# Operand rows in another order, more and shorter operand loads, and three reorderings in an attention and mixture-of-experts kernel

**Trace summary.** How to read it: one execution, slowest core, us unless ns; L and a number is a source line. 1 busy time by engine, 2 the same in 40 slices (tenths; PEclk the granted TensorE clock), 3 DMA queues, 4 the chain that set the end, 5 groups by cost and what they waited for, 6 DMA issues and landing times. The chain is left out here.

```text
span 685.4 us, 12274 instructions
## 1 busy us (share of the span) xinstructions
PE 534.0 (78%) x3190; PEld 350.4 (51%) x3191; DVE 348.3 (51%) x1001; ACT 272.1 (40%) x665; POOL 273.7 (40%) x332
## 2 busy tenths in 40 slices
PE   3755288888899999859405999089999999999950
PEld 2323155555555666534103777056767776767640
DVE  2315367877777888620671344024444444444388
ACT  2534066756666666625202333023333333333310
POOL 6416024556345333440036777713333333333400
PEclk9886599999999999979856999679999999999995
DMA  5498865654536520037014443323333233333298
GB/s 187 122 253 217 230 172 148 181 144 123 148 107 180 124 55 9 5 115 225 0 41 149 154 157 123 108 62 101 104 95 105 94 100 99 103 97 99 80 390 297
DMA packets 51846, 90.89 MB, mean 133 GB/s; under 512 B 11889, under 2 KB 41841, under 8 KB 49841
## 3 DMA queue, kind: packets, MB, share of 16 engines
q1 hardware_dynamic: 42813, 63.34, 33.1%
q0 software_dynamic: 8992, 27.05, 10.8%
HBM read 54.40 MB, written 32.28 MB: 126 GB/s over the span
## 5 line engine op out<-in xcount | busy, mean ns | idle before, releaser
L1348 PE MATMUL f_up_ps<-w_up,f_x_t 128*128 (+1 forms) x412 | 144.0, 472 | 0.5 <-ACT f_x_t L1379 0.5
L1287 POOL DMA_INDIRECT token_y<-f_y,f_y_rows x71 | 68.2, 961 | 131.8 <-DVE f_y L1422 128.7
L1403 DVE TENSOR_TENSOR f_act<-f_up_ps,f_gated 128x176 f32<-128x176 f32 x103 | 35.2, 342 | 101.8 <-ACT f_gated L1386 101.7
L777 DVE TENSOR_REDUCE row_max<-score_ps 128x8 f32<-128x512 f32 x128 | 84.3, 681 | 0.8
L656 ACT ACTIVATE probs<-shift_ps 128x512 f32<-128x512 f32 x128 | 73.0, 596 | 28.6 <-PE shift_ps L495 27.2
L1348 PEld LDWEIGHTS f_up_ps<-w_up,f_x_t 128*128 128x128 f32 x412 | 71.2, 193 | 25.7 <-issue 1.6
L1386 ACT ACTIVATE f_gated<-f_up_ps 128x176 f32<-128x176 f32 x103 | 32.7, 318 | 98.5 <-PE f_up_ps L1348 98.5
L1311 PE MATMUL f_xt_ps<-ident,f_x_in 128*128 128x128 f32 x190 | 37.2, 278 | 41.7 <-DMA f_x_in<-xn_all 21.7
L1367 PE MATMUL f_y_ps<-w_down,f_act_t 88*128 (+1 forms) x206 | 64.0, 392 | 5.9 <-issue 5.7
L1368 PE MATMUL f_y_ps<-w_down,f_act_t 88*128 (+1 forms) x206 | 61.7, 381 | 0.0
L1263 POOL DMA_INDIRECT sorted_x<-xn_all,row x56 | 53.8, 962 | 19.5 <-issue 16.2
(11 more groups left out here) (153 smaller groups left out, 863.1 us busy)
## 6 DMA issues: line engine op xcount, KB each, us to landing
q_op<-q_dram SPq DMA_DIRECT2D x48, 256.0 KB
f_x_in<-sorted_x SPq DMA_DIRECT2D x71, 128.5 KB, 2.0
f_chosen<-token_y POOLq DMA_DIRECT2D x8, 1024.0 KB, 14.7
q_dram<-q_parts SPq DMA_DIRECT2D x24, 256.0 KB, 4.2
k_op<-k_dram SPq DMA_DIRECT2D x48, 128.0 KB
x_sb<-in_x SPq DMA_DIRECT2D x8, 512.0 KB, 7.4
xn_all<-in_ctx_t SPq DMA_DIRECT2D x8, 512.0 KB, 5.9
out<-x_sb SPq DMA_DIRECT2D x16, 256.0 KB, 5.6
```

Of the source, the lines that this page charges most:

```text
L777: nc.vector.reduce_max(row_max[:, p % 2, 8 * u:8 * u + 8], score_ps[u % 2][:].rearrange("p (n t) -> p n t", t=SEQ), AX.X).then_inc(max_rea ...
L1287: nc.gpsimd.indirect_dma_start(io.token_y, bass.IndirectOffsetOnAxis(ap=y_rows[k % WAYS][:], axis=0), y_sb[k % WAYS][:], None).then_inc(y_ ...
L1348: last = nc.tensor.matmul(up_ps[b][:], x_t[b][:, h], w_up[:, h, e, :], start=(h == 0), stop=(h == HALVES - 1))
```

**Timings so far.**

| what | value |
|---|---|
| median of three runs | 686.78 us |
| the profiled execution | 687.19 us, span 685.4 us |
| TensorE busy | 534.0 us (78%) |
| VectorE, ScalarE, GpSimd busy | 348.3, 272.1, 273.7 us |
| first score product of the loop | at 58.57 us |
| TensorE busy from 110 to 150 us | 35.63 us of 40 |
| TensorE busy from 200 to 250 us | 46.89 us of 50 |

**Computes.**

```python
def _L0_xattn_ref(q, k, v, Wq, Wk, Wv, Wfc, bfc):   # 32 heads, 8 groups, head size 8
    qh = (q @ Wq.T).reshape(N, S_, HEADS, HEAD_DIM).transpose(0, 2, 1, 3)
    kh = (k @ Wk.T).reshape(N, S_, GROUPS, HEAD_DIM).transpose(0, 2, 1, 3)
    vh = (v @ Wv.T).reshape(N, S_, GROUPS, HEAD_DIM).transpose(0, 2, 1, 3)
    kh = jnp.repeat(kh, GROUP_HEADS, axis=1)
    vh = jnp.repeat(vh, GROUP_HEADS, axis=1)
    score = jnp.einsum('bhqd,bhkd->bhqk', qh, kh) / math.sqrt(HEAD_DIM)
    out = jnp.einsum('bhqk,bhkd->bhqd', jax.nn.softmax(score, axis=-1), vh)
    return out.transpose(0, 2, 1, 3).reshape(N, S_, EMBED) @ Wfc.T + bfc
...
x = x + _L0_xattn_ref(_layernorm(x), ctx_2048, ctx_2048, Wq, Wk, Wv, Wfc, bfc)
x = x + _L0_ffn_ref(_layernorm(x), gate_w, w1, w2, sw1, sw2, sw3)   # 8 experts, top 2, and a shared one
```

**Patch.** Four things change. The rows of an operand are ordered with the pair of parts outermost, so that a set of 16 rows stands on 16 adjacent partitions where it stood on every eighth; the parts of the pairs change places between query and key, and the scratch in DRAM has the chunk outermost. The operands are loaded in runs of 4 KB of a row, the three query parts of the first three pairs in one go: 25 issues a chunk where there were 14 (and one more, or two, for the constant rows of the first three chunks). In the prologue x and context loads are issued ahead of the stores and operand loads. In the loop, TensorE issues the heads' transposes of tile k - 3 ahead of the last shifted product, and ScalarE copies them between the last two exponentials of that pass, where it did so at the start of the next pass.

```diff
-Q_PART = (0, 0, 0, 1, 1, 2)
-K_PART = (0, 1, 2, 0, 1, 0)
+Q_PART = (0, 1, 2, 0, 1, 0)
+K_PART = (0, 0, 0, 1, 1, 2)
...
+RUN = 4 * CHUNK
+LOADS = 16 * (3 * 4 + len(K_PART) * 2 + 1)
...
+ROWS = 2 * HEAD_DIM
...
-                    for op, of, part in ((k_op[b], io.k_dram, K_PART[n]), (q_op[b], io.q_dram, Q_PART[n])):
-                        sp.dma_start(op[n::HEAD_DIM].rearrange("p h i n -> p (h i n)"),
-                                     of[part, c:c + 1].rearrange("c a (d h) n -> (c a d) (h n)", d=HEAD_DIM)
-                                     ).then_inc(qkv_in[b], 16)
+                def load(op, of, first, part, count):
+                    rows = of[c, part:part + count].rearrange("t a (d h) n -> (t a d) (h n)", d=HEAD_DIM)
+                    into = op[ROWS * first:ROWS * (first + count)].rearrange("p h i n -> p (h i n)")
+                    for n in range(0, into.shape[1], RUN):
+                        sp.dma_start(into[:, n:n + RUN], rows[:, n:n + RUN]).then_inc(qkv_in[b], 16)
...
+                        load(q_op[b], io.q_dram, 0, 0, 3)
+                    elif quarter == 1:
+                        load(k_op[b], io.k_dram, 0, 0, 1)
+                        load(k_op[b], io.k_dram, 1, 0, 1)
+                        load(k_op[b], io.k_dram, 2, 0, 1)
...
+                    elif quarter == 2:
+                        load(q_op[b], io.q_dram, 3, 0, 2)
+                    else:
+                        load(k_op[b], io.k_dram, 3, 1, 1)
+                        load(k_op[b], io.k_dram, 4, 1, 1)
+                        load(k_op[b], io.k_dram, 5, 2, 1)
+                        load(q_op[b], io.q_dram, 5, 0, 1)
...
+            load_x(3)
+            sp.dma_start(w_out[:], io.wfc).then_inc(out_weights_in, 16)
+            load_context(2)
             store_queries(0)
             store_keys(0)
-            load_operands(0, range(HEAD_DIM))
-            load_context(2)
-            load_x(3)
-            sp.dma_start(w_out[:], io.wfc).then_inc(out_weights_in, 16)
+            load_operands(0, range(CHUNK_TILES))
             load_x(4)
+            load_context(3)
             store_queries(1)
             store_keys(1)
-            load_operands(1, range(HEAD_DIM))
-            load_context(3)
+            load_operands(1, range(CHUNK_TILES))
+            load_x(5)
             store_queries(2)
             store_keys(2)
-            load_x(5)
...
                 if b_on:
                     shifted(k - 2, 2)
                     values(k - 2, 0)
-                    shifted(k - 2, 3)
                 if c_on:
                     to_features(k - 3)
+                if b_on:
+                    shifted(k - 2, 3)
...
-                if d_on:
-                    copy_heads(k - 4)
...
                 if b_on:
-                    exponentials(k - 2, (2, 3))
+                    exponentials(k - 2, (2,))
+                if c_on:
+                    copy_heads(k - 3)
+                if b_on:
+                    exponentials(k - 2, (3,))
```

More of the change, by code:

```diff
@@ L25 @@
 EPS = 1e-5
-Q_PART = (0, 0, 0, 1, 1, 2)
-K_PART = (0, 1, 2, 0, 1, 0)
+Q_PART = (0, 1, 2, 0, 1, 0)
+K_PART = (0, 0, 0, 1, 1, 2)
 UNITS = 4
 BUFFERS, MAX_ROW = 3, len(Q_PART)
-LOADS = 16 * (2 * len(Q_PART) + 2)
+RUN = 4 * CHUNK
+LOADS = 16 * (3 * 4 + len(K_PART) * 2 + 1)
 HP = HEADS // 2
@@ L223, in store_queries @@
                 for t in range(3):
-                    sp.dma_start(io.q_dram[t, c:c + 1].rearrange("c a p n -> p (c a) n"),
+                    sp.dma_start(io.q_dram[c:c + 1, t].rearrange("c a p n -> p (c a) n"),
                                  q_parts[:, c % 2, t].rearrange("p (a i) h q -> p a (i h q)", a=2)
@@ L230, in store_keys, with load_operands @@
                 for t in range(3):
-                    sp.dma_start(io.k_dram[t, c:c + 1].rearrange("c a p n -> p (c a) n"),
+                    sp.dma_start(io.k_dram[c:c + 1, t].rearrange("c a p n -> p (c a) n"),
                                  k_parts[:, t, 0:2 * CHUNK].rearrange("p (a n) -> p a n", a=2)
                                  ).then_inc(k_stored, 16)
-            def load_operands(c, pieces):
+            def load_operands(c, quarters):
                 b = c % BUFFERS
[L238 to L244, removed]
+                def load(op, of, first, part, count):
[3 more added lines that the diff above has]
+                        sp.dma_start(into[:, n:n + RUN], rows[:, n:n + RUN]).then_inc(qkv_in[b], 16)
+                for quarter in quarters:
+                    if quarter == 0:
+                        sp.wait_ge(q_stored[c % 2], STORED * (c // 2 + 1))
+                        sp.wait_ge(k_stored, STORED * (c + 1))
+                        if c >= BUFFERS:
+                            sp.wait_ge(shifted_done, UNITS * CHUNK_TILES * (c - BUFFERS + 1))
+                        load(q_op[b], io.q_dram, 0, 0, 3)
[3 more added lines that the diff above has]
+                        load(k_op[b], io.k_dram, 2, 0, 1)
@@ L245, in load_operands @@
                         if c < BUFFERS:
-                            sp.dma_start(k_op[b][n::HEAD_DIM].rearrange("p g i n -> p (g i n)"), io.k_rest
+                            sp.dma_start(k_op[b][ROWS * MAX_ROW:].rearrange("p g i n -> p (g i n)"), io.k_rest
                                          ).then_inc(rest_in[b], 16)
-                            unused = q_op[b][n::HEAD_DIM]
+                            unused = q_op[b][ROWS * MAX_ROW:]
                         else:
-                            unused = q_op[b][n::SEQ]
+                            unused = q_op[b][ROWS * MAX_ROW::HEAD_DIM]
@@ L251, in load_operands @@
                         sp.dma_start(unused.rearrange("p h i n -> p (h i n)"), io.q_rest[0:unused.shape[0]]
                                      ).then_inc(qkv_in[b], 16)
-                        continue
-                    for op, of, part in ((k_op[b], io.k_dram, K_PART[n]), (q_op[b], io.q_dram, Q_PART[n])):
-                        sp.dma_start(op[n::HEAD_DIM].rearrange("p h i n -> p (h i n)"),
-                                     of[part, c:c + 1].rearrange("c a (d h) n -> (c a d) (h n)", d=HEAD_DIM)
-                                     ).then_inc(qkv_in[b], 16)
+                    elif quarter == 2:
[5 more added lines that the diff above has]
+                        load(q_op[b], io.q_dram, 5, 0, 1)
@@ L262, in place_maxima @@
                 for n in range(4):
-                    row = MAX_ROW + n // 2 + SEQ * (n % 2)
+                    row = ROWS * (MAX_ROW + n // 2) + HEAD_DIM * (n % 2)
                     sp.dma_start(q_op[b][row:row + 1, :, i, :],
@@ L295, in _ @@
                     if to_load < CHUNKS:
-                        per_slot = HEAD_DIM // CHUNK_TILES
-                        load_operands(to_load, range(quarter * per_slot, (quarter + 1) * per_slot))
+                        load_operands(to_load, (quarter,))
                 c, j = chunk_of(k)
@@ L369, in _ @@
             nc.gpsimd.memset(minus_half[:], -0.5).then_inc(half_set, 1)
-            nc.gpsimd.memset(k_parts[:].rearrange("p t n -> p (t n)").bitcast(F32), 0.0).then_inc(k_zeroed, 1)
             pool.wait_ge(half_set, 1)
             deviation(0)
+            nc.gpsimd.memset(k_parts[:].rearrange("p t n -> p (t n)").bitcast(F32), 0.0).then_inc(k_zeroed, 1)
             for op in v_op:
@@ L376, in _ @@
             pool.wait_ge(v_zeroed, len(v_op))
+            pool.wait_ge(k_zeroed, 1)
             pool.wait_ge(offset_ready, 2)
@@ L467, in scores @@
                 if us[0] == 0 and i == 0:
-                    pe.wait_ge(rest_in[b], 32)
+                    pe.wait_ge(rest_in[b], 16)
                     pe.wait_ge(qkv_in[b], LOADS * (p // (CHUNK_TILES * BUFFERS) + 1))
@@ L688, in _ @@
             for k in range(TILES + 4):
-                b_on, c_on, d_on = 2 <= k <= TILES + 1, 3 <= k <= TILES + 2, 4 <= k
+                b_on, c_on = 2 <= k <= TILES + 1, 3 <= k <= TILES + 2
                 c, j = chunk_of(k)
-                if d_on:
-                    copy_heads(k - 4)
                 if 1 <= k <= TILES:
@@ L1463, in scratch @@
             return nc.dram_tensor(name, shape, dt, kind="Internal").ap()
-        io.q_dram = scratch("q_dram", [3, CHUNKS, 2, P, CHUNK], BF16)
-        io.k_dram = scratch("k_dram", [3, CHUNKS, 2, KV, CHUNK], BF16)
+        io.q_dram = scratch("q_dram", [CHUNKS, 3, 2, P, CHUNK], BF16)
+        io.k_dram = scratch("k_dram", [CHUNKS, 3, 2, KV, CHUNK], BF16)
         io.sorted_x = scratch("sorted_x", [MAX_TILES * P, ROW], F32)
@@ L1525 @@
     token = _np.arange(P)
-    k_rest = _np.zeros((2, HEAD_DIM, GROUPS * CHUNK_TILES, 2, SEQ), _np.uint16)
+    k_rest = _np.zeros((2, 2, HEAD_DIM, GROUPS * CHUNK_TILES, 2, SEQ), _np.uint16)
     for a in range(2):
-        k_rest[a, 0, :, a] = 0xBF80
+        k_rest[:, a, 0, :, a] = 0xBF80
     blank = _np.zeros((P, BLANK_TILES, ROW), _np.float32)
@@ L1543 @@
         "in_ident": _np.eye(P, dtype=_np.float32),
```

(4 more changed lines are left out.)

**Estimate beforehand.** It took TensorE as near its limit in the attention loop, with the queue engine that issues all transfers the next limit. From 687 us it took 6 and 2 us and added 1: 680 us, range 668 to 692.

**Outcome.** The kernel now needs 0.54% more time.

The changed kernel takes 691.48 us against 687.19 us, medians of 16 runs each on the same chips: a ratio of 1.0054 (95% interval 1.0042 to 1.0066), so 0.5% slower. The profiled execution took 693.88 us, its span is 692.0 us, where it was 685.4 us before.

The account below looks back on a forecast made before the run.

Parts of the forecast that it names:

- 8 us of gains and 1 us of loss: Whole kernel: 6 us gained in passes after the last load, 2 us at the start, 1 us lost while operands load.
- TensorE's wait with the transpose of the maxima: Attention loop, 110 to 330 us: wait on ScalarE's copy of transposed heads, 16.3 us in 27 waits, should nearly go.
- the last ten passes give 6 us: Attention loop after the last operand load: some ten passes keep the gain of 0.6 us each, 6 us.
- the queue engine SyncE would be full: Passes 1 to 24, while operands load: issuing fills the queue, maxima come late, zero to one us lost.
- the 670 us that the prediction gave for this case: Whole kernel, if new issues are shorter than 0.63 us: more of the 16.3 us wait shows, about 670 us.
- one chunk's issues: Issuing for a chunk of four passes after the change: maxima, 25 operand loads, stores, x and context, 30.7 us.
- the start gains 2 us: Program start: VectorE waits 36.2 us for x; third and fourth chunks arrive earlier, so only 2 us gained.
- The strongest way to the other side: Operand loads: 48-row issues over 0.63 us, or ten bunched issues delaying maxima some 2 us per chunk, six chunks: 692 us.

**Why the prediction was wrong.**

Forecast were 680 us, 668 to 692, and faster with a chance of 0.55, against 687.19 us before. Measured were 691.48 us: inside the range, on the other side. That it lies so near is luck: the prediction had 8 us of gains and 1 us of loss, the runs show 16 us of gains and nearly 20 us of losses.

The main cause is the new operand loads, rows and issues together. The changed order of the heads and of the prologue, without the new rows and loads, took 672.26 us, a ratio of 0.9766, so these two parts gain 16 us; the new rows and loads lose nearly 20 us and turn the whole to 1.0054. Against the kernel with these two parts alone, the loop of the changed kernel is 12.9 us longer (202.7 against 189.8 us) and starts 7.9 us later (85.86 against 77.98 us).

- That TensorE's wait with the transpose of the maxima, for the copy of the transposed heads, would nearly go: right. With that part alone the kernel took 677.27 us and its loop was 13.1 us shorter, against 16.3 us of wait counted.
- That this wait was 0.6 us in every pass, so that the last ten passes give 6 us: mis-sized. The mean hid two kinds of pass. In those with projections the wait was 0.87 us and three of four fell from 7.74 to 6.87 us; in the late ones it was 0.39 us and they fell from 5.35 to 5.15 us, so that twelve late passes give 12 x 0.19 = 2.3 us. The gain lay where the prediction gave it up.
- That the queue engine SyncE would be full and bring the maxima late, at a loss of zero to one microsecond: right as a mechanism, at a wrong price, and this is the step that failed. Most issues turned out shorter than assumed (six in 2.73 to 2.90 us, so 0.46 to 0.48 us each and not 0.63; some sets of six took up to 4.2 us), and the 670 us that the prediction gave for this case did not come either: the loop was 15.3 us longer than with the heads alone. The prediction compared one chunk's issues with the 30.4 us that four early passes take, and applied the answer to all passes in which operands are loaded. The passes after the last projection take 5.15 us, 20.6 us for four, while loads go on, and there SyncE was occupied for 26.2 us with the transfers of four passes (218.76 to 244.94 us). The maxima were issued 6.1 us after they were ready and TensorE stood. It also priced a stall at its length: after 3.5 us of waiting the granted clock came back at 0.50, and the pass took 10.30 us instead of 5.15. With the four transfers of a tile's maxima made one, and all 25 loads kept, 13.1 of the 15.3 us came back (679.70 us).
- That the transfers would run as before once issued: an assumption that the prediction didn't state, and the one that cost it the start. With rows on adjacent partitions and otherwise the loads of before the kernel took 714.17 us; with rows at every eighth partition and the same loads 670.47 us. The packets of the same 63.34 MB took 311 us on each transfer engine instead of 228 us. In the changed kernel this is milder (253 us), but from 60 to 80 us its engines moved 166 GB/s where they had moved 238.
- That the start gains 2 us: the new order alone gained 6.8 us (second transpose of the maxima at 76.66 instead of 83.47 us; 681.60 us for the kernel), and the new rows and loads took back 9.2 us (85.86 us). The start stays as late with 13 issues a chunk (85.52 us) and with fewer issues for the maxima (85.69 us). With the 14 loads of before it comes at 94.57 us with the rows adjacent and at 76.59 us with the rows apart; with the rows apart, six more issues a chunk move it only from 77.98 to 79.94 us. So it is for the most part their place and not the count of issues.
- The strongest way to the other side was named as maxima held up by slow or bunched issues, with 692 us. That is one part of what happened; the other, slower transfers, was not seen.

Of why the place of the rows matters the runs show only the transfers' times. The Trainium skill, "SBUF — State Buffer", section "Door 1: The DMA port swizzle (why `[64,N]` ≈ `[32,N]`)", says that the speed of a transfer goes by how many of 16 ports its partitions reach, and its table gives four ports for partitions 0 to 15; by its formula every eighth partition of 128 reaches eight, by our working. The trace agrees in direction: 311 us of packets on each transfer engine with 16 adjacent partitions, 228 us with 16 spread ones. An estimate: the operand loads (six pairs of parts for each of eight chunks) are 48 x 384 KB, 18.9 MB; at the 179 GB/s over a share of 0.68, so 263 GB/s, that were measured from 110 to 150 us with the rows apart, they take 72 us, and with the additional 83 us (311 less 228), 155 us, so about twice as long. No run here looked at a port.

How the loop's loss in the changed kernel divides between late issue and maxima held up in flight can be read from its trace in part. Six times TensorE waits there for maxima, 10.6 us in all, and each wait is shorter than the time by which its set was issued after being ready (1.5 to 6.1 us); if the sets had landed earlier by as much, none would be left. But in four of the six, 7.1 us of waiting, the set stood right behind a load of three query parts at once and took 5.5 to 7.3 us to land, where that of the wait of 3.11 us took 1.7 to 1.9. There both were needed. What each is worth alone stays open: the single transfer of maxima, which gave back 13.1 of the 15.3 us, was made to shorten the issuing, but it also put fewer transfers in flight.

A version that beats both kernels came of this: the new order of the heads and the prologue, x of chunks 4 and 5 among the first loads, and the old rows with their 14 loads took 665.16 us, a ratio of 0.9652 (0.9620 to 0.9685).

**What to carry to other kernels.**

When one queue issues both bulk loads and a small transfer that the next product waits for, add up its issue times against the shortest pass in which the loads go on, not against the mean; and cut the number of small transfers first. Before rows of an operand are moved to make a load simpler, look at which partitions each load now writes: the same bytes to 16 adjacent partitions took the transfer engines much longer than to 16 spread ones. A change of several parts is worth taking apart even where its total is near zero: here two parts gained 16 us and the third lost nearly 20.

**What the runs showed of the hardware that was not expected.**

The time of an issue went by where its rows stand. With 16 adjacent partitions an operand load is issued in 0.42 us, and the next follows after 0.47 us:

```profile
29.87 0.42 SPq L243 DMA_DIRECT2D q_op<-q_dram  x1
30.34 0.42 SPq L243 DMA_DIRECT2D k_op<-k_dram  x1
```

With the same rows at every eighth partition and the same loads it takes 0.59 us, and the next follows after 0.64 us:

```profile
29.63 0.59 SPq L255 DMA_DIRECT2D q_op<-q_dram  x1
30.27 0.59 SPq L255 DMA_DIRECT2D k_op<-k_dram  x1
```

So the placement that issues faster transfers more slowly. And shorter runs helped the small transfers among them: with the rows apart, cutting 16 KB rows into 8 KB runs lowered the longest landing of the maxima from 6.7 to 3.4 us, though the kernel lost 12 us by the additional issues. And a wait of TensorE had no fixed price: one of 2.18 us was followed by a granted clock of 0.62, one of 3.11 us by 1.00, and one of 3.50 us by 0.50.
